# Sixteen offsets to a register load, and a different schedule for counting edges around the turn between two graph layers

### What does this kernel compute?

```python
def rgcn(x, W, root, bias):                      # edge weight ew is scaled to 0..1
    m = sum((edge_type == r)[:, None] * (x[src] @ W[r]) for r in range(4)) * ew[:, None]
    return segment_sum(m, dst, 3125) + x @ root + bias
h = rgcn(relu(rgcn(x, W1, root1, b1)), W2, root2, b2)
x = layernorm(x + h)
e = concat([x[src], x[dst]]) @ W + b             # third layer
x = layernorm(x + sigmoid(segment_sum(e, dst, 3125)) + softplus(x))
```

### Which lines change?

The register loads take up to 16 offsets instead of 8. The schedule of counts is new: none in steps 299 to 322; twelve between the 25 dense products, one after every second product (all handled at step 323 by the other engines); then in layer 2 three of four steps up to step 542 (before: four of five up to step 422, then three of five), and every third step after that, as before. The last count moves from step 614 to step 596. The parts of a buffer are cleared every third step instead of every second.

```diff
+OFFSETS = 16
+GAP_JOBS = 12
+CLEAR_EVERY = 3
-    elif s < START + 3 * HOT or (s % 5 if later < 100 else later % 5 not in (0, 2) if later < 220 else later % 3 == 0):
-        free.append(s)
-COUNT_STEPS = free[:TILES]
+GAP = TILES - HOT
+    if s < START + 3 * HOT:
+        many = 1
+    elif later < 0:
+        many = 1 if later < -24 and s % 5 else 0
+    elif later == 0:
+        many = GAP_JOBS
+    else:
+        many = 1 if (later % 4 if later < 220 else later % 3 == 0) else 0
+    for n in range(min(many, TILES - tile)):
+        JOB_LIST.append((s, "counts", tile))
+        tile += 1
...
-        CLEAR_AT[COUNT_STEPS[END[k - 2] - 1] + 18 + 2 * n] = k, n
+        CLEAR_AT[COUNT_STEPS[END[k - 2] - 1] + 16 + CLEAR_EVERY * n] = k, n
...
             def offset(k, tile):
                 n = tile - FIRST[k]
-                if n % BATCH == 0:
-                    count = min(BATCH, END[k] - tile)
+                if n % OFFSETS == 0:
+                    count = min(OFFSETS, END[k] - tile)
...
                 if layer == 1 and t == HOT:
-                    for b in ORDER1:
+                    for n, b in enumerate(ORDER1):
                         add_dense(1, b)
+                        if n % 2 and n // 2 < GAP_JOBS:
+                            count_edges(JOB_LIST[JOB_AT[GAP][n // 2]][2])
...
-                    if step in JOBS:
-                        kind, tile = JOBS[step]
+                    for i in JOB_AT.get(step, ()) if step != GAP else ():
+                        kind, tile = JOB_LIST[i][1:]
```

More of the change, by code:

```diff
@@ L101 @@
     CHUNKS[next((j for j in range(BANKS) if STRIDE * (j + 1) >= P * (c + 1)), BANKS - 1)].append(c)
-JOBS = {}
-free = []
+GAP = TILES - HOT
+JOB_LIST = []
+tile = 0
 for s in range(START, STEPS):
-    later = s - (TILES - HOT)
+    later = s - GAP
     if s < START + 3 * HOT and (s - START) % 3 == 1:
-        JOBS[s] = "weights", (s - START) // 3
-    elif s < START + 3 * HOT or (s % 5 if later < 100 else later % 5 not in (0, 2) if later < 220 else later % 3 == 0):
-        free.append(s)
-assert len(free) >= TILES
-COUNT_STEPS = free[:TILES]
[L115 to L119, removed]
+        JOB_LIST.append((s, "weights", (s - START) // 3))
+        continue
+    if s < START + 3 * HOT:
[9 more added lines that the diff above has]
+        tile += 1
+assert tile == TILES
+JOB_AT = {}
+for i, (s, kind, tile) in enumerate(JOB_LIST):
+    JOB_AT.setdefault(s, []).append(i)
+JOB_OF = {(kind, tile): i for i, (s, kind, tile) in enumerate(JOB_LIST)}
+COUNT_STEPS = [s for s, kind, tile in JOB_LIST if kind == "counts"]
 DENSE_FROM = HOT + START + 3 * HOT + 4
@@ L154 @@
     for n in range(CLEAR_PARTS):
-        CLEAR_AT[COUNT_STEPS[END[k - 2] - 1] + 18 + 2 * n] = k, n
-    assert COUNT_STEPS[END[k - 2] - 1] + 18 + 2 * CLEAR_PARTS + 2 < COUNT_STEPS[FIRST[k]]
+        CLEAR_AT[COUNT_STEPS[END[k - 2] - 1] + 16 + CLEAR_EVERY * n] = k, n
+    assert COUNT_STEPS[END[k - 2] - 1] + 16 + CLEAR_EVERY * (CLEAR_PARTS - 1) + 2 < COUNT_STEPS[FIRST[k]]
 assert len(CLEAR_AT) == CLEAR_PARTS * (REGIONS - 1)
@@ L428, in hot_source @@
             def hot_source(i):
-                kind, tile = JOBS[JOB_STEPS[i]]
+                kind, tile = JOB_LIST[i][1:]
                 if i >= UMS:
@@ L499, in _ @@
                     if t < TILES:
-                        if step in JOB_AT and JOB_AT[step] + HOT_LEAD < len(JOB_STEPS):
-                            hot_source(JOB_AT[step] + HOT_LEAD)
+                        for i in JOB_AT.get(step, ()):
+                            if i + HOT_LEAD < len(JOB_LIST):
+                                hot_source(i + HOT_LEAD)
                         if step in CLEAR_AT:
@@ L754, in hot_offset @@
             def hot_offset(tile):
-                if tile % BATCH == 0:
-                    count = min(BATCH, HOT - tile)
+                if tile % OFFSETS == 0:
+                    count = min(OFFSETS, HOT - tile)
                     at = OFFSET_AT[REGIONS] + tile
@@ L760, in hot_offset @@
                         skip_runtime_bounds_check_because="clamped to this range where it is worked out")[1]
-                return hot_offsets[tile % BATCH]
+                return hot_offsets[tile % OFFSETS]
             def hot(i):
-                kind, tile = JOBS[JOB_STEPS[i]]
+                kind, tile = JOB_LIST[i][1:]
                 if kind == "counts":
@@ L888, in _ @@
                             select(step + LEAD)
-                        if step in JOB_AT:
-                            if JOB_AT[step] + HOT_LEAD < len(JOB_STEPS):
-                                hot(JOB_AT[step] + HOT_LEAD)
-                            kind, tile = JOBS[step]
+                        for i in JOB_AT.get(step, ()):
+                            if i + HOT_LEAD < len(JOB_LIST):
+                                hot(i + HOT_LEAD)
+                            kind, tile = JOB_LIST[i][1:]
                             if kind == "counts":
@@ L1241, in last_layer @@
                     if n == 0:
-                        pe.wait_ge(s_cadd, len(JOB_STEPS))
+                        pe.wait_ge(s_cadd, len(JOB_LIST))
                     if n == 2:
```

### What did one profiled run look like?

How to read it: one execution, slowest core, us unless ns; L and a number is a source line. 1 busy time by engine, 2 the same in 40 slices (tenths; PEclk the granted TensorE clock), 3 DMA queues, 4 the chain that set the end, 5 groups by cost and what they waited for, 6 DMA issues and landing times.

```text
span 1012.9 us, 16627 instructions
## 1 busy us (share of the span) xinstructions
PE 740.8 (73%) x4120; PEld 525.8 (52%) x4120; DVE 705.6 (70%) x2362; ACT 556.2 (55%) x1448; POOL 615.5 (61%) x650
## 2 busy tenths in 40 slices
PE   4576767777778965697666666766666777899996
PEld 2454555554566644565444444544545656665553
DVE  7876665878798776516775778778676787635455
ACT  9298898888797635824444844385223333233121
POOL 6777777777777777237777667677635777710000
PEclk9976677899899979888757787788557898989999
DMA  6122222222222235112235112611111112219931
GB/s 176 49 54 53 58 58 59 58 64 58 59 71 63 70 99 189 29 31 53 53 91 175 46 45 53 209 52 48 44 27 40 48 52 53 53 26 218 225 68 29
DMA packets 92414, 76.16 MB, mean 75 GB/s; under 512 B 59979, under 2 KB 81214, under 8 KB 92318
## 3 DMA queue, kind: packets, MB, share of 16 engines
q0 software_dynamic: 20672, 42.38, 15.8%
q1 hardware_dynamic: 71358, 32.25, 13.1%
q10 hardware_dynamic: 288, 0.40, 0.1%
HBM read 59.45 MB, written 15.53 MB: 74 GB/s over the span
## 4 chain that ended last, share of the span: by engine, by line
PE 39%; DVE 27%; ACT 16%; issue 13%; DVEq 4%; POOL 1%; DMA 0%; ACTq 0%; POOLq 0%
DVE counts L809 12%; PE ps L1254 10%; PE ps L1086 6%; PE ps L1168 5%; ACT away L435 5%; DVE sel L671 4%; ACT hot_src L438 4%; DVE hot_dst L772 4%; ACT scratch L444 3%; PE ps L1091 3%; DVEq L747 3%; PE ps L1102 3%; PE ps L1166 2%; PE ps L1138 2%; PE ps L1122 2%
## 5 line engine op out<-in xcount | busy, mean ns | idle before, releaser
L403 POOL DMA_INDIRECT msg<-h_rows,src_i x323 | 307.2, 951 | 170.1 <-issue 84.2
L403 POOL DMA_INDIRECT msg<-in_x_rows,src_i x323 | 308.1, 954 | 103.8 <-issue 92.1
L809 DVE TENSOR_TENSOR counts<-ps,counts 128x288 f32 (+17 forms) x483 | 230.7, 478 | 158.5 <-issue 69.8
L1086 PE MATMUL ps<-sel,msg 128*128 128x96 f32 x1292 | 285.8, 313 | 5.0 <-DVE sel L671 2.5
L1086 PEld LDWEIGHTS ps<-sel,msg 128*128 128x128 f32 x1292 | 246.8, 238 | 59.8 <-issue 33.8
L435 ACT ACTIVATE away<-iota,srcmod 128x128 f16<-128x128 f16 x459 | 183.3, 399 | 114.6 <-PE ps L1102 70.6
L671 DVE TENSOR_SCALAR sel<-iota,key,w 128x96 f32<-128x96 f32 x646 | 212.3, 349 | 15.7 <-PE ps L1086 1.0
L1091 PE MATMUL ps<-zeros 128*128 128x256 bf16 x646 | 207.4, 321 | 13.4 <-issue 11.5
L1102 PE MATMUL ps<-hot_dst,hot_src 128*128 128x300 bf16 (+16 forms) x340 | 114.9, 338 | 77.5 <-DVE counts L809 66.9
L438 ACT ACTIVATE hot_src<-away 128x128 bf16<-128x128 f16 x459 | 142.0, 309 | 14.5
L772 DVE TENSOR_SCALAR hot_dst<-iota,ckey 128x600 bf16<-128x600 f16 (+17 forms) x391 | 131.0, 335 | 0.0
(11 more groups left out here) (173 smaller groups left out, 602.3 us busy)
## 6 DMA issues: line engine op xcount, KB each, us to landing
counts_dram<-counts SPq DMA_DIRECT2D x3, 4000.0 KB
counts<-counts_dram SPq DMA_DIRECT2D x15, 800.0 KB, 6.6
msg<-in_x_rows,src_i POOLq DMA_INDIRECT x323, 2.5
msg<-h_rows,src_i POOLq DMA_INDIRECT x323, 2.5
nodes_t<-in_x SPq DMA_DIRECT2D x25, 64.0 KB, 2.0
h_rows<-h_nm SPq DMA_DIRECT2D x25, 64.0 KB
out_y<-h_nm SPq DMA_DIRECT2D x24, 64.0 KB
wall<-in_w SPq DMA_DIRECT2D x2, 256.0 KB, 4.0
```

The source lines that it names most:

```text
L403: pool.indirect_dma_start(msg[:, step % MSGS, :], None, rows, bass.IndirectOffsetOnAxis(src_i[:, t:t + 1], 0))\
L809: ins = V.tensor_tensor(place, found.rearrange("p (b d) -> p b d", d=span), place, ALU.add)
L1086: T.matmul(ps[:, bass.ds(column, COLS)], msg[:, step % MSGS, :], sel[:, step % SELS, :], start=False, stop=False, skip_group_check=True).t ...
```

### What were the times without the change?

| | |
|---|---|
| median of 3 runs | 1010.43 us (1009.91 to 1010.92) |
| profiled execution | 1014.79 us, span 1012.9 us |
| busy: PE, DVE, ACT, POOL | 740.8, 705.6, 556.2, 615.5 us |
| gathers, both layers (POOL) | 646 of about 0.95 us, 0.30 us apart when nothing holds them |
| POOL's wait for layer 1's rows | 31.59 us, up to 443.94 us |
| dense products of layer 2 | 442.23 to about 459.7 us |
| parts cleared by ACT | 50, mean 1610 ns |
| chain that ended last | PE 39%, DVE 27%, ACT 16%, issue 13%, DVEq 4% |

### What happened to the run time?

Slower: a run takes 1.0% more time than it did.

The changed kernel takes 1020.22 us (1019.03 to 1021.6, 4 runs) against 1010.17 us in the same runs of before: a ratio of 1.010, 95% interval 1.0082 to 1.0117. The profiled execution spans 1019.8 us instead of 1012.9 us.

The account below looks back on a forecast made before the run. GpSimd's gathers were taken to bound layer 1, VectorE and its chain with TensorE layer 2, and gathers again from about 800 us. Terms -3 - 8 - 3 + 17 + 5, about +8 us, gave 1017 us, range 1001 to 1027.

Parts of the forecast that it names:

- the term for the loads: Register loads of offsets: some thirty fewer, at about 0.22 us an offset and 0.09 us fixed, save about 3 us.
- the term for the tail of layer 1: Layer 1, steps 299 to 322: taking 19 counts out shortens the tail and saves 8 us, an estimate.
- Clears every third step: Tail of layer 1, clears alternating with sources on ScalarE: spreading the clears gives perhaps 3 us more.
- The dense products with twelve counts between them: Gap between layers 1 and 2: twelve count matmuls and weight loads make it grow by about 5 us.
- Up to step 542, 13 counts more in layer 2: Layer 2's steps: 165 counts against 152, 6 wide (+10 us) and 7 narrow (+7 us) more, cost 17 us.
- the forecast's prices: Layer 2, from windows of the profile: 0.57 us a step, 1.62 us a wide count, 1.09 us a narrow one.
- Six counts fewer at the end: End of layer 2, where gathers set the pace: six counts fewer return nothing.
- The rival on the other side: Tail catches up with its last gather, saving 20 us; queued work hides the dense gap: 1000 us; faster overall 0.35.

### Why was the prediction right, and what in it was not?

The prediction was 1017 us, slower, by a sum of +8 us; the kernel takes 1020.2 us against 1010.2 us. It was right in direction, and right about where the largest loss would be. That the size came out as well is in part luck: the term for the loads was wrong in sign, by 9 to 13 us, and the term for the tail of layer 1 too small by 2 to 9 us the other way, so that the two errors cancelled in part.

**Main cause.** A step is one gathered edge tile, and a count is one edge tile added to the third layer's matrix of edge counts. Eighteen counts more were put into steps 423 to 542 of layer 2 (90 instead of 72), where VectorE and its chain with TensorE set the pace. In the profile these steps took 204.8 us instead of 177.7 us, 27.1 us more; VectorE had 19.4 us more work in them, and TensorE's count products waited 51.9 us instead of 39.1 us for its additions. With only layer 2's old density put back into the changed kernel they took 172.4 us and the kernel 1000.6 us, 0.99 of the time before. With only the new density put into the kernel before, they took 218.9 us and the kernel 1040.9 us, 1.03 of the time before.

**Second cause.** Loading sixteen offsets at once. With eight to a load, and all else as changed, the kernel took 1012.1 us, level with before (0.9994); with sixteen in the kernel before and nothing else it took 1017.2 us (1.0058). So the new schedule as a whole gives back in these 120 steps what it gains in the tail of layer 1 and in the first hundred steps of layer 2, and the loads put about 10 us on top.

Point by point:

- *"The sixteen-wide load should save little", about 3 us.* This step failed: the loads of sixteen cost 6 to 10 us. The price read for a load, 0.22 us an offset, held for the hot tiles and the later regions (eight in 1.84 us, sixteen in 3.62 us), but 21 of the 65 loads of before fetched eight in 0.60 us, which the longest, median and shortest of the profile's row did not show. The total fell by more than was forecast, from 95.8 us to 89.6 us. But the total alone was the wrong thing to add up. Around a load of sixteen for the hot tiles VectorE stood idle 3.40 us at once, around one of eight 1.51 us; by step 170 of layer 1 the kernel was 8.8 us late, and only 0.2 us late with eight to a load. That one long stall holds the chain between VectorE and TensorE longer than two short ones with work between them fits this, but was not followed stall by stall. When the offsets were laid out so that sixteen took 1.10 us, the kernel took 977.5 us.
- *The tail of layer 1 saves 8 us, with 19 counts taken out of it.* Layer 2's first gather came 9.9 us earlier, 434.05 us instead of 443.94 us, in spite of the lag. Without the lag, with eight offsets to a load, it came at 427.19 us, 16.8 us earlier. That taking counts out shortens the tail was right, and the size was too small. The clears of a buffer on ScalarE, every third step instead of every second, fall into the same steps and are in these numbers.
- *Clears every third step, 3 us.* Not tested by itself; open.
- *The dense products with twelve counts between them, 5 us.* From layer 2's first gather to its first step the kernel took 19.0 us instead of 15.8 us, 3.2 us more. In all traces it is 17.3 to 19.4 us with the twelve counts and 15.5 to 15.8 us without them: somewhat less than forecast.
- *Up to step 542, 13 counts more in layer 2 cost 17 us.* The net was right, +16.5 us in the profile, but by two errors that cancel: the first hundred steps took 10.6 us less, where five narrow counts fewer were worth 5.5 us, and the next 120 took 27.1 us more, where the forecast's prices give 22.8 us. The price per count was low. By the prediction's prices, 1.62 us for a wide count (added in two halves) and 1.09 us for a narrow one, the 6 wide and 12 narrow ones in the 120 steps make 22.8 us, 4 us under the 27.1 measured; where 13 of the 18 were wide it makes 26.5 us, and 32.4 and 41.2 us were measured. Where the rest comes from was not separated. The prices were solved from two windows of 40 us, at granted clocks of 0.59 and 0.95, so they mix the clock into what a step and a count cost; in the 120 steps the clock was 0.72 before, 0.69 in the changed kernel and 0.76 with the old density put back.
- *The first hundred steps of layer 2.* With five counts fewer they took 132.4 us, and with the old number of counts put back into the changed kernel 133.0 us, so there the gain over the 143.0 us of before isn't the counts'. Yet five counts fewer in the kernel before, and nothing else, brought them to 130.6 us. What sets the time there stays open. The loads are a part of it: with eight to a load these steps took 126.9 us, and with padded offsets 116.2 us.
- *Six counts fewer at the end return nothing.* They returned a little: from step 542 to the last the profile took 110.3 us instead of 112.8 us, and four traces with 18 counts left took 108.6 to 110.3 us where two with 24 took 112.8 and 113.4 us.

The rival on the other side, a kernel of 1000 us because the tail catches up by 20 us, had a part of the truth: the tail gave 16.8 us with eight offsets to a load, and the kernel with the old density, even with long loads, took 1000.6 us.

### What carries over to other kernels?

Work that is moved out of one stage must be priced in the stage that receives it, at that stage's own rate: here 18 counts more cost 27 to 41 us where VectorE sets the pace, while 13 more in the last hundred steps cost 10 us. A register load on the engine that sets the pace is a stall, and its length matters beside the sum: in the changed kernel sixteen offsets at a time instead of eight cut the sum of the loads from 95.1 to 89.6 us and cost about 8 to 10 us, and loads that took 1.10 us instead of 3.62 us saved 42.8 us. Fetch fewer at a time, or make the fetch short. Look at the spread of such loads, not at their median alone; the shortest ones show what the longer ones could be.

### What did the runs show of the hardware?

A register load's time depends on where its values lie. In the kernel before, eight offsets of the first region, which begins at the start of the table, took 0.60 us, and eight of a later one, which begins at an odd place, 1.84 us. Two of its loads, the first at a multiple of eight:

```profile
L747 DVEq TENSOR_LOAD <-off_i x1: 599/599/599, 62.5 to 62.5; - x1
...
L747 DVEq TENSOR_LOAD <-off_i x1: 1840/1840/1840, 691.5 to 691.5; - x1
```

With every region begun at a multiple of sixteen offsets, loads of sixteen went from 3.62 us to 1.10 us, 0.07 us an offset instead of 0.23 us, and the kernel took 977.5 us where the one before took 1011.5 us in the same runs. An even place alone isn't enough: the hot tiles' offsets begin at place 426, a multiple of two but not of four, and took 1.86 us for eight. On TensorE's queue four column numbers from place 68 of another table, a multiple of four but not of eight, took 0.33 us, while four hot offsets from place 490 took 0.97 us. Whether multiples of four or eight would do for the offsets was not tried. The number of values counts too: TensorE's loads of eight column numbers took 0.59 us, those of the last seven 1.06 to 1.07 us, though they begin at a multiple of eight; four, seven and eight values in the kernel before:

```profile
L1078 PEldq TENSOR_LOAD <-col_i x1: 332/332/332, 453.3 to 453.3; - x1
...
L1078 PEldq TENSOR_LOAD <-col_i x1: 1061/1061/1061, 882.6 to 882.6; - x1
...
L1078 PEldq TENSOR_LOAD <-col_i x1: 592/592/592, 876.6 to 876.6; - x1
```

The Trainium skill, on the page "Runtime: NRT & Kernel Launch", section "Instruction fetch mechanics", gives about 200 ns a register, even in bulk, for register loads that the page describes as coming from HBM. The loads here read a table in SBUF, and no run here loads these registers from HBM. The loads of the later regions and of the hot tiles lie near that figure (3.62 us for sixteen, 0.23 us each); those laid out from multiples of sixteen, at 0.07 us, do not, and there the measurement decides.

Some loads were far longer than their offsets explain, up to 7.53 us in the changed kernel and 5.72 us before. They fell into the three stretches of some 15 us in which a region of counts, 4000 KB, is stored: from 386 to 390 us of the kernel before, inside a load of 4.88 us, the DMA engines were busy all the time and moved 348 GB/s, against 49 GB/s from 500 to 504 us, where a load of eight took 1.85 us. The windows of before, with the clock, the DMA engines' busy share and GB/s at the end:

```profile
386.00:390.00 4.00, 0.15 (x2) 0.00 (x0) 0.00 (x0) 1.20 (x4) 2.84 (x3) 1.00 1.03 348
500.00:504.00 4.00, 1.76 (x9) 1.18 (x8) 1.94 (x6) 0.00 (x0) 2.86 (x4) 0.52 0.19 49
```

That the transfer holds the load up fits this, but was not tested.
